# Attention's softmax reciprocal, from a power on GpSimd to a reciprocal on VectorE

**Profiler page.** The page is one execution under the profiler, slowest core; times in us unless marked ns, Lnnn a source line. Parts: engine busy times, 40 slices in busy tenths (PEclk is TensorE's granted clock), DMA queues, the critical chain, the costliest instruction groups (busy, mean ns, idle before and its releaser), DMA issues. The chain is left out here.

```text
span 2358.5 us, 41222 instructions
## 1 busy us (share of the span) xinstructions
PE 1957.8 (83%) x10738; PEld 1610.9 (68%) x10739; DVE 1438.4 (61%) x2938; ACT 1228.8 (52%) x2773; POOL 939.9 (40%) x1278
## 2 busy tenths in 40 slices
PE   7787685469999899999898999889999861999991
PEld 4465473348778777778777778778778630888881
DVE  5576576347677776677776777777777753122212
ACT  2533422147677666677666677667667620333330
POOL 1122122235555554555554555555555515000005
PEclk9797787589999999999999999999999985999996
DMA  8000000042332332332332332332422105333224
GB/s 276 0 0 0 0 0 0 19 103 50 91 76 48 91 77 50 86 80 49 88 79 52 86 80 49 89 78 50 101 69 56 35 4 191 114 108 100 87 85 154
DMA packets 87252, 168.40 MB, mean 71 GB/s; under 512 B 18840, under 2 KB 62649, under 8 KB 85689
## 3 DMA queue, kind: packets, MB, share of 16 engines
q1 hardware_dynamic: 72648, 152.83, 25.1%
q0 software_dynamic: 3072, 8.39, 1.1%
q10 hardware_dynamic: 11376, 5.41, 0.8%
HBM read 134.21 MB, written 21.89 MB: 66 GB/s over the span
## 5 line engine op out<-in xcount | busy, mean ns | idle before, releaser
L899 POOL TENSOR_TENSOR recip<-total,minus_one 128x1 f32<-128x1 f32 x512 | 283.4, 553 | 531.3 <-ACT probs L1040 526.0
L1040 ACT ACTIVATE probs<-scores,low 128x128 f32<-128x128 f32 (+7 forms) x512 | 382.9, 748 | 87.3 <-PE misc L1014 56.9
L1133 DVE TENSOR_TENSOR pt_lo<-turned,pt_hi 128x512 fp32r<-128x512 f32 (+2 forms) x640 | 385.7, 608 | 67.5 <-ACT pt_hi L1048 64.2
L902 POOL TENSOR_SCALAR probs<-probs,recip 128x128 f32<-128x128 f32 (+7 forms) x512 | 384.4, 751 | 105.7 <-POOL recip L899 105.5
L1127 DVE CUSTOM_DVE_ANT_0 scores<-scores,near 128x128 f32<-128x128 f32 (+7 forms) x512 | 389.0, 760 | 56.8 <-PE scores L955 55.0
L1048 ACT CAST pt_hi<-turned 128x512 fp32r<-128x512 f32 (+2 forms) x640 | 333.8, 522 | 136.5 <-PE turned L965 127.3
L965 PE MATMUL turned<-ident,probs 128*128 128x128 f32 x2304 | 385.6, 277 | 12.3 <-POOL probs L902 6.1
L965 PEld LDWEIGHTS turned<-ident,probs 128*128 128x128 f32 x2304 | 286.5, 142 | 68.1 <-DVE pt_lo L1133 16.6
L984 PE MATMUL outs<-pt_hi,v 128*128 128x512 f32 (+2 forms) x640 | 283.9, 444 | 57.1 <-DVE o_t L1139 48.7
L954 PE MATMUL scores<-k_hi,q 128*128 128x512 f32 (+2 forms) x768 | 284.9, 371 | 28.4 <-issue 15.0
L955 PE MATMUL scores<-k_lo,q 128*128 128x512 f32 (+2 forms) x768 | 265.2, 353 | 0.0
(11 more groups left out here) (224 smaller groups left out, 3649.0 us busy)
## 6 DMA issues: line engine op xcount, KB each, us to landing
weights<-in_w_moe SPq DMA_DIRECT2D x41, 2048.0 KB
k_hi<-k_hi SPq DMA_DIRECT2D x96, 256.0 KB, 2.9
k_lo<-k_lo SPq DMA_DIRECT2D x96, 256.0 KB, 4.3
w_raw<-in_w_qkv SPq DMA_DIRECT2D x16, 768.0 KB, 4.4
near<-bias_rows SPq DMA_DIRECT2D x64, 128.0 KB, 2.1
q_swap<-q SPq DMA_DIRECT2D x32, 256.0 KB, 4.9
q<-q SPq DMA_DIRECT2D x32, 256.0 KB, 4.2
q<-q_swap SPq DMA_DIRECT2D x32, 256.0 KB, 3.0
```

The lines of the kernel that those rows point to most:

```text
L899: nc.gpsimd.tensor_tensor(recip[:, n:n + 1], total[:, n:n + 1], minus_one[:], ALU.pow).then_inc(s_rc, 1)
L902: nc.gpsimd.tensor_scalar(rows[:], rows[:], recip[:, n:n + 1], 1.0, ALU.mult, ALU.mult).then_inc(s_nm, 1)
L1040: nc.scalar.activation(probs[g][r][:], scores[n % 2][:, 0:width], ACT.Exp, bias=low[:, n:n + 1], scale=-1.0, accum_out=total[:, n:n + 1]). ...
L1133: nc.vector.tensor_tensor(lo[:, cols], turned[m % 2][:, out], hi[:, cols].bitcast(F32), ALU.subtract).then_inc(s_tl, 1)
```

**Old kernel.**

| what | value |
|---|---|
| median of 3 runs | 2357.01 us (2356.16 to 2360.42) |
| profiled execution | 2360.42 us, span 2358.5 us |
| TensorE matmul busy | 1957.8 us (83%) |
| VectorE busy | 1438.4 us (61%) |
| ScalarE busy | 1228.8 us (52%) |
| GpSimd busy | 939.9 us (40%) |
| first and last start of the 512 powers | 492.0 and 1880.3 us |

**Reference program.**

```python
attn = jnp.einsum('bhtd,bhsd->bhts', q, k) * scale
attn = attn + bias.transpose(2, 0, 1)[None]
attn = jnp.where(causal[None, None], -jnp.inf, attn)
attn = jax.nn.softmax(attn, axis=-1)
out = jnp.einsum('bhts,bhsd->bhtd', attn, v).transpose(0, 2, 1, 3).reshape(b, t, H * D)
return jnp.einsum('btf,ef->bte', out, Wo)
```

**Patch.** The power with exponent -1 on GpSimd is replaced by a reciprocal on VectorE, which reads `total` and writes `recip` as before. VectorE gets an event of the kind "scale", which the existing entry of `moved` puts at n + 0.95, ahead of the minimum of unit n + 1. It waits there until ScalarE has finished unit n's exp. GpSimd waits for the reciprocal alone.

```diff
-        minus_one = sb("minus_one", [P, 1])
...
-            nc.gpsimd.memset(minus_one[:], -1.0)
...
             def scale(it, n, b, k):
 
-                wait_apart(pool, s_pass, s_exp, it * UNITS + n + 1 + 2)
-                nc.gpsimd.tensor_tensor(recip[:, n:n + 1], total[:, n:n + 1], minus_one[:], ALU.pow).then_inc(s_rc, 1)
                 wait_apart(pool, s_pass, s_rc, it * UNITS + n + 1)
                 rows = probs[(n // 4) % 2][n % 4]
                 nc.gpsimd.tensor_scalar(rows[:], rows[:], recip[:, n:n + 1], 1.0, ALU.mult,
...
+            def reciprocal(it, n, b, k):
+                dve.wait_ge(s_exp, it * UNITS + n + 1 + 2)
+                nc.vector.reciprocal(recip[:, n:n + 1], total[:, n:n + 1]).then_inc(s_rc, 1)
+
...
-            run_windows(dve, "dve", {"stats": stats_of, "normalize": normalize, "x_turn": x_turn, "scores": lowest, "turn": turned_low, "out": out_sum, "misc": misc_use, "no_misc": no_misc})
+            run_windows(dve, "dve", {"stats": stats_of, "normalize": normalize, "x_turn": x_turn, "scores": lowest, "scale": reciprocal, "turn": turned_low, "out": out_sum, "misc": misc_use, "no_misc": no_misc})
```

**Effect.** New time over old: 1.011, so slower.

| | before | changed |
|---|---|---|
| median | 2356.59 us (2350.47 to 2360.42) | 2384.72 us (2371.97 to 2388.55) |
| ratio of changed to before | | 1.011, 95% interval 1.009 to 1.0132 |
| span of the profiled execution | 2358.5 us | 2379.1 us |

The medians in the table are of four runs each. The ratio is over all 24 runs of the changed kernel, whose median is 2381.3 us. By it the change made the kernel 1.1% slower, some 26 us. It lies in the attention: by the source line's view, the first transposition of probabilities starts at 503.0 us before and 503.1 after, the last at 1891.2 and 1909.7.

The account below looks back on a forecast made before the run. The prediction took TensorE to bound the attention, the only stage touched, and summed 2357 + 25 (VectorE's cost reaching TensorE) - 8 (powers removed from GpSimd) to about 2374 us. It predicted 2372 us, range 2345 to 2402.

Parts of the forecast that it names:

- TensorE bounds the attention, and GpSimd isn't the busy engine: In the attention, TensorE is the bound, 275 us busy of 300, against 222 for VectorE and 162 for GpSimd.
- VectorE's new wait at the wide tiles: On VectorE, the next row minimum waits for exp(n): 0.15 us a unit, 77 us, plus 72 us of reciprocals, together 150.
- One part in six of wait and work alike reaches TensorE: Of 150 us more on VectorE, one part in six reaches TensorE, 25 us; the rest falls into idle time.
- The removed powers give 8 us: Removing 512 powers, 283 us, from GpSimd, held off the path, gains 6 us, 10 with weight loads; the sum takes 8.
- The sum, 25 us of cost less 8 of gain: For the whole kernel, 2357 + 25 - 8, about 2374 us.
- The way to the other side: VectorE's idle time takes the whole wait and earlier scaling removes GpSimd's waits: about 2347 us; chance of faster 0.24.

**Why the direction was right and the time fell in the range, and the terms of the sum were wrong.**

**What slowed the kernel.** The reciprocal stands on VectorE just ahead of the next unit's row minimum, and it waits for ScalarE's exp, which that minimum doesn't need. With this wait alone added to the kernel before, and nothing else, it took 37 us more (ratio 1.0168, 1.0153 to 1.0184). The whole change cost some 26 us (1.011, 1.009 to 1.0132). With the same reciprocal put behind the next minimum the kernel took 2352.4 us against 2358.6 of before (0.9965, 0.9948 to 0.9981). The cause of the 26 us is thus the place of the wait in an ordered queue. It is not the work: a reciprocal at the same place without a wait cost nothing.

**How it reaches the end.** Before, the minimum started up to 0.73 us (median, after exps of 1024 columns) ahead of the previous exp's end. Now it starts 0.20 us behind it. The next exp waits for it (ScalarE's idle time for the minimum rose from 26.7 to 78.1 us), and the low parts of the transposed probabilities come late (TensorE's products with v waited 28.5 us for them, and 7.6 before). TensorE has the most to do in this stage, 275 us of 300 in the kernel before, and its matmuls' idle time over the attention rose from 115.8 to 133.5 us, nearly all of the 18.4 us that the attention grew by. Their busy time stayed (1272.4 and 1273.2 us), and so did the granted clock of that stretch (0.97 both times).

**TensorE bounds the attention, and GpSimd isn't the busy engine: right.** With GpSimd's busy time in 300 us down from 162 to 101 us the kernel still got slower.

**VectorE's new wait at the wide tiles: right in the sum, not in its parts.** The prediction took 0.15 us of later start and 0.14 us of reciprocal a unit, 150 us in all. By the starts in the two traces the minimum moved from a mean of 0.07 us behind the exp's end to 0.36 us, 0.29 us a unit, 147 us. But the wait alone, without a reciprocal, moved it by 0.30 us (to 0.38). So the wait was twice the size that was taken for it, and the reciprocal behind the wait added nothing: the minimum starts a median 0.2 us behind the exp's end with it (0.196) and without it (0.214).

**One part in six of wait and work alike reaches TensorE: wrong, though near in the sum (26 us of 147).** The step put 72 us of reciprocals and 77 us of waiting into one sum of "VectorE time", as if both cost the same. The reciprocals alone, without a wait, cost nothing (78.4 us of work, ratio 0.9998, 0.9987 to 1.0009). The wait alone cost 37 us, where its share of the sum was 13. Of the 35.8 us by which the attention grew in its profiled execution, 25.9 are idle time of TensorE's matmuls and 9.9 longer busy time. Here the work fell into idle time that VectorE had anyway; the wait tied two queues together, minimum to exp and exp to minimum. VectorE's minimums waited 157.6 us for the exp and ScalarE's exps 83.6 us for the minimum with the wait alone, where the kernel before had 26.7 us of the second.

**The removed powers give 8 us: wrong twice.** Alone they gave 23 us (0.9911, 0.9893 to 0.9928). The prediction held GpSimd to be off the path and counted only idle time ahead of the transpositions, 6 us for the matmuls and 4 for the weight loads. As idle time that was a fair count. Without the powers TensorE's wait for scaled probabilities fell from 17.1 to 0.3 us (before, 6.1 ahead of matmuls and 11.0 ahead of weight loads), but of the 11.0 us 4.6 lay under running matmuls and the rest where the matmuls idled too. The matmuls' idle time over the attention fell by only 3.9 us, from 115.8 to 111.9. What it had no term for is busy time: the same matmuls took 14.7 us less (1272.4 to 1257.7), and TensorE was at the lower of its two clock levels (1.2 and 2.4 GHz) for 58.0 us of the attention in place of 88.7. At half speed 30.7 us are worth some 15 us, by estimate. The mean granted clock over a run was 0.919 to 0.925 in the four runs without powers and 0.913 to 0.921 in the 19 of the kernel before beside them. Why the clock was granted for longer was not tried and stays open. And in the changed kernel the gain wasn't there: with the wait in place, the kernel without powers took 2394.5 us and the one with them 2395.7. The wait had already cut TensorE's idle time for the scaling from 17.1 to 4.0 us; that GpSimd was ready in time because everything else ran later is the likely reason, but not shown. So the two parts of the change don't add: 23 gained and 37 lost would make 14 us, and some 26 were lost.

**The sum, 25 us of cost less 8 of gain.** It comes to 2374 us, and 2372 was forecast. Measured were 2384.7 us in four runs and 2381.3 over all 24, inside the range, and that is partly luck, as errors on both sides cancelled. The wait was undersized by 24 us, the work oversized by 12, and the gain of 8 was nearly nil; together with the 12 us below, 17 + 24 - 12 + 8 - 12 is 25 us. The wait with the powers away measured 37 us (2394.5 against 2357.4). The reciprocal behind the wait gave some 12 us back: with it and without powers 2381.1 us, without it 2394.5. The two traces show the minimum a median 0.018 us earlier per unit with the reciprocal between, 9 us in all, and TensorE's wait for the low parts at 26.7 in place of 37.0 us, but that was not tried by itself and stays an explanation by argument.

**The way to the other side** named in the prediction was that VectorE's idle time takes the whole of the wait, 2347 us. It doesn't with the reciprocal ahead of the minimum; with it behind the minimum it nearly does (2352.4 us, and 18.2 us of idle time ahead of the reciprocals instead of 110.6). TensorE's matmuls then idled 115.1 us in the attention, as in the kernel before (115.8). That this kernel is faster than before goes with the clock: matmul busy time was 8 us shorter, with 61.4 us at 1.2 GHz in place of 88.7. What separates it from 2335.2 us without powers or reciprocals, 17 us, is left open. Of the 20 us between the two profiled executions 10 lie outside the attention, where the kernels are alike, and only 3 are idle time of matmuls in it. No run had the powers away and a reciprocal that waits for nothing.

**Not seen beside it:** a contention between VectorE and GpSimd. VectorE's low parts of 512 columns took 689 ns with the powers on GpSimd, 687 in the changed kernel and 688 with the powers gone. The Trainium skill (SBUF — State Buffer, "Summary: rules for kernel authors") says that the second of the two engines to issue is blocked until the first has finished, when VectorE is in a 2-port mode or has two SBUF inputs while GpSimd reads SBUF. These low parts have one input in SBUF and one in PSUM, and their times agree with the rule in so far as nothing moved.

**What to carry to other kernels.**

In an engine with a fixed order, ask of each moved instruction what it waits for and which instruction stands behind it that doesn't need that: here that place decided between 1.1% slower and 0.35% faster, while 78 us of added work cost nothing. Price the wait and the work apart, and don't add a gain elsewhere without asking whether the engine that it frees would still be late once the new wait is there. Don't add the idle time ahead of weight loads to that ahead of matmuls. For the low parts the first grew by 34.6 us in the changed kernel (25.1 to 59.7) and the second by 20.9, and the attention by 18.4. Take the change of the matmuls' idle time, and look beside it at their busy time and the granted clock.

**What the runs showed that was not expected.**

- GpSimd was 55% busy in the stage, and taking its 512 powers away (553 ns each, and 0.21 us until the scaling started) gave 0.9%. Only 3.9 us of this is idle time of TensorE's matmuls; 14.7 us is busy time, with TensorE at 1.2 GHz for 58.0 us of the attention in place of 88.7.
- A bare wait ahead of the minimum cost more than the same wait carried by a reciprocal of 161 ns: 2394.5 against 2381.1 us.
